# The last low-weight products of two chunks run on the two row halves of TensorE

## The diff under test

For queries, keys, values, gates and shared up, the four products that need all 128 rows run first for both chunks of a pair (`whole`). The fifth product, high part of the last 64 columns with the low weights, runs over 64 rows only: for the first chunk on rows 0 to 63, for the second on rows 64 to 127. For the second chunk the high part is copied by ScalarE into the upper 64 partitions (`xt[LOW, 3]` in attention, `x3dup` in shared up). In attention, a pair is two successive chunks; in shared up, it is the gate and the up half of one chunk. The first chunk of group 3 of shared up keeps the five products.

```diff
+def whole(xt, blocks, cols, tok):
+    for a, b in ((0, 0), (0, 1), (1, 0), (2, 2)):
+        yield xt[:, a, tok], blocks[:, b, cols]
...
-        xt = sa("xt", [P, 3, GN], F32R)
+        xt = sa("xt", [P, 4, GN], F32R)
...
+        with nc.sbuf_tensor("x3dup", [P, 2, GN], F32R) as x3dup:
+            pass
...
+        TOP, LOW = slice(0, D1), slice(D1, P)
...
-                act.activation(xt[0:D1, 2, :], bank[1][0:D1, :], ACT.Copy).then_inc(s_hi, 1)
+                act.activation(xt[TOP, 2, :], bank[1][TOP, :], ACT.Copy).then_inc(s_hi, 1)
+                act.wait_ge(s_hi, 3 * g + 2)
+                act.activation(xt[LOW, 3, :], xt[TOP, 2, :].bitcast(F32), ACT.Copy).then_inc(s_hi, 1)
...
+            def double(g):
+                act.wait_ge(s_hi3, 2 * g + 2)
+                if g >= 2:
+                    act.wait_ge(s_sgu, HTILES * (g - 1))
+                act.activation(x3dup[LOW, g % 2, :], x3t[TOP, 2, g * GN:(g + 1) * GN].bitcast(F32),
+                               ACT.Copy).then_inc(s_dup, 1)
...
+            double(0)
             logits(0)
...
             shared(0, 5, HTILES)
+            double(1)
...
+            double(2)
             shared(2, 0, HTILES)
...
+            double(3)
             shared(3, 0, 1)
...
             def keys_queries(g, pair):
...
-                    for k, (x, w) in enumerate(pieces(xt, wqk, slice(m * P, (m + 1) * P), slice(0, GN))):
+                    for k, (x, w) in enumerate(whole(xt, wqk, slice(m * P, (m + 1) * P), slice(0, GN))):
                         if m == 0 and k in (2, 3):
                             pe.wait_ge(s_lo, 2 * g + k - 1)
-                        mm = pe.matmul(bank[2 + m % 2][:, :], w, x, start=k == 0, stop=k == 4)
-                    mm.then_inc(s_proj, 1)
+                        pe.matmul(bank[2 + m % 2][:, :], w, x, start=k == 0, stop=False)
+                if pair == 0:
+                    pe.wait_ge(s_hi, 3 * g + 3)
+                for odd, r in enumerate((TOP, LOW)):
+                    m = 2 * pair + odd
+                    pe.matmul(bank[2 + odd][:, :], wqk[r, 3, m * P:(m + 1) * P], xt[r, 2 + odd, :], start=False,
+                              stop=True).then_inc(s_proj, 1)
...
             def values_gates(g):
...
-                    for k, (x, w) in enumerate(pieces(xt, wvg, slice(0, 448), slice(t * P, (t + 1) * P))):
-                        mm = pe.matmul(bank[2 + t % 2][:, 0:448], x, w, start=k == 0, stop=k == 4)
-                    mm.then_inc(s_proj, 1)
+                    for k, (x, w) in enumerate(whole(xt, wvg, slice(0, 448), slice(t * P, (t + 1) * P))):
+                        pe.matmul(bank[2 + t % 2][:, 0:448], x, w, start=k == 0, stop=False)
+                    if t % 2 == 0:
+                        continue
+                    for odd, r in enumerate((TOP, LOW)):
+                        n = t - 1 + odd
+                        pe.matmul(bank[2 + odd][:, 0:448], xt[r, 2 + odd, n * P:(n + 1) * P], wvg[r, 3, :],
+                                  start=False, stop=True).then_inc(s_proj, 1)
...
             def shared_up(g, m):
...
+                halves = g < GROUPS - 1 or m > 0
                 for k in range(2):
                     c = EXPERTS * CHUNK + k * SHARED + m * P
-                    for n, (x, w) in enumerate(pieces(x3t, wgu, slice(c, c + P), bass.ds(g * GN, GN))):
+                    for n, (x, w) in enumerate((whole if halves else pieces)(x3t, wgu, slice(c, c + P),
+                                                                             bass.ds(g * GN, GN))):
                         mm = pe.matmul(bank[2 + 2 * (m % 2) + k][:, :], w, x, start=n == 0, stop=n == 4)
+                if halves:
+                    if m < 2:
+                        pe.wait_ge(s_dup, g + 1)
+                    for k, (r, x) in enumerate(((TOP, x3t[TOP, 2, g * GN:(g + 1) * GN]), (LOW, x3dup[LOW, g % 2, :]))):
+                        c = EXPERTS * CHUNK + k * SHARED + m * P
+                        mm = pe.matmul(bank[2 + 2 * (m % 2) + k][:, :], wgu[r, 3, c:c + P], x, start=False, stop=True)
                 mm.then_inc(s_sgu, 1)
```

More of the change, by code:

```diff
@@ L210, in tower @@
         s_hi = sem("s_hi")
+        s_dup = sem("s_dup")
         s_lo = sem("s_lo")
@@ L724, in low @@
             def low(g):
-                dve.wait_ge(s_hi, 2 * g + 1)
+                dve.wait_ge(s_hi, 3 * g + 1)
                 dve.tensor_tensor(xt[:, 1, :], bank[0][:, :], xt[:, 0, :].bitcast(F32), ALU.subtract).then_inc(s_lo, 1)
-                dve.wait_ge(s_hi, 2 * g + 2)
+                dve.wait_ge(s_hi, 3 * g + 2)
                 dve.tensor_tensor(xt[D1:P, 2, :], bank[1][0:D1, :], xt[0:D1, 2, :].bitcast(F32),
@@ L1083, in embed @@
                 wait(pe, s_lo, 2 * g)
+                wait(pe, s_hi, 3 * g)
                 for t in range(GT):
@@ L1148, in keys_queries @@
                 if pair == 0:
-                    pe.wait_ge(s_hi, 2 * g + 1)
+                    pe.wait_ge(s_hi, 3 * g + 1)
                 for m in (2 * pair, 2 * pair + 1):
```

## The program it belongs to

```python
h = layernorm(conv3 | conv5 | conv7 of one_hot(ids)) * gamma + beta
x = layernorm(h)
q, k, v = elu(x @ Wq) + 1, elu(x @ Wk) + 1, x @ Wv           # 192 -> 256 each
S_t = S_{t-1} + k_t v_t^T;  z_t = z_{t-1} + k_t               # causal, per head
h = h + (concat(q_t S_t / max(q_t z_t, 1e-6)) @ Wo) * sigmoid(x @ Wg)
x = layernorm(h)
gates, idx = top2(softmax(x @ router))                        # normalized to sum 1
routed = sum over top2 of gate * (silu(x @ w_gate[e]) * (x @ w_up[e])) @ w_down[e]
shared = (silu(x @ ws_gate) * (x @ ws_up)) @ ws_down          # 192 -> 768 -> 192
alpha = sigmoid(x @ sg_w + sg_b)
h = h + alpha * shared + (1 - alpha) * routed
```

## Baseline

| what | before |
|---|---|
| median of 3 runs | 336.48 us (333.54 to 338.31) |
| the profiled execution's own time | 335.99 us |
| its span | 334.2 us |
| mean granted TensorE clock | 0.956 |
| TensorE busy | 285.7 us (86%) |
| VectorE busy | 196.7 us (59%) |
| ScalarE busy | 150.4 us (45%) |
| GpSimd busy | 135.9 us (41%) |
| chain that ended last, by engine | PE 58%, DVE 13%, issue 9%, POOL 7%, DMA 6%, ACT 3% |
| chain, first group | PE L1159 from 23.59 us for 2.59 us, then ACT emb L502 from 27.29 us |

### Its profile

One profiled execution on the slowest core, in us unless ns is written; L12 is line 12 of the kernel. 1 busy time (PEld: TensorE's weight loads), 2 busy tenths in 40 slices (PEclk: granted clock), 3 DMA queues, 4 the chain that ended last, 5 costly groups with the idle time before them and its releaser, 6 DMA issues.

```text
span 334.2 us, 5780 instructions
## 1 busy us (share of the span) xinstructions
PE 285.7 (86%) x1702; PEld 251.8 (75%) x1703; DVE 196.7 (59%) x526; ACT 150.4 (45%) x355; POOL 135.9 (41%) x149
## 2 busy tenths in 40 slices
PE   1668998987897999999599999498799799899990
PEld 1646887867785887777488988398798799898890
DVE  2756669789678865776846232054555556552485
ACT  3238875754574576138012022025465565554240
POOL 0701551472339262011457777101533543545142
PEclk9999999995998999999699999789999999999996
DMA  6999150013003105000112222311422422211692
GB/s 180 237 214 210 37 166 1 3 47 94 0 0 97 47 2 208 5 2 0 48 49 71 79 76 82 97 36 37 130 81 75 116 84 83 85 49 60 183 320 89
DMA packets 25164, 29.07 MB, mean 87 GB/s; under 512 B 3175, under 2 KB 21178, under 8 KB 25142
## 3 DMA queue, kind: packets, MB, share of 16 engines
q1 hardware_dynamic: 21624, 21.72, 24.9%
q0 software_dynamic: 3408, 7.00, 6.1%
q10 hardware_dynamic: 110, 0.08, 0.1%
HBM read 16.36 MB, written 12.42 MB: 86 GB/s over the span
## 4 chain that ended last, share of the span: by engine, by line
PE 58%; DVE 13%; issue 9%; POOL 7%; DMA 6%; ACT 3%; SPq 2%; DVEq 0%; POOLq 0%; ACTq 0%
PE bank L1359 11%; PE bank L1225 8%; PE bank L1377 7%; PE bank L1169 4%; POOL sorted_x L462 4%; PE bank L1121 4%; PE bank L1159 3%; PE bank L1179 3%; PE bank L1243 3%; DMA wgu<-routed 3%; PE bank L1110 2%; POOL rstd L396 2%; PE bank L1140 2%; PE bank L1198 1%; PE bank L1347 1%
## 5 line engine op out<-in xcount | busy, mean ns | idle before, releaser
L471 POOL DMA_INDIRECT routed<-ys,dest x39 | 37.9, 972 | 61.9 <-ACT ys L651 31.5
L1225 PE MATMUL bank<-x3t,wgu 128*128 128x512 f32 x240 | 59.9, 406 | 0.0
L1225 PEld LDWEIGHTS bank<-x3t,wgu 128*128 128x128 f32 x240 | 45.7, 193 | 10.3
L606 ACT ACTIVATE sg<-bank 128x512 f32<-128x512 f32 x24 | 14.3, 598 | 63.0 <-PE bank L1225 62.9
L396 POOL TENSOR_TENSOR rstd<-var_eps,half_neg 128x4 f32<-128x4 f32 (+1 forms) x12 | 13.1, 1088 | 63.0 <-DVE var_eps L698 62.9
L462 POOL DMA_INDIRECT sorted_x<-x,pos x32 | 31.7, 992 | 16.2 <-issue 15.9
L1243 PE MATMUL bank<-wsdn,hid 128*128 128x192 f32 x192 | 34.6, 340 | 0.0
L799 DVE TENSOR_TENSOR hid<-bank,sg 128x512 f32<-128x512 f32 x24 | 16.5, 689 | 30.1 <-ACT sg L606 26.2
L1243 PEld LDWEIGHTS bank<-wsdn,hid 128*128 128x128 f32 x192 | 33.6, 201 | 0.5
L1028 DVE TENSOR_TENSOR hs<-bank,sgs 128x192 f32<-128x192 f32 x39 | 13.9, 357 | 25.4 <-ACT sgs L644 24.8
L409 POOL TENSOR_TENSOR wgu<-stage,wgu 128x768 f32 (+1 forms) x12 | 23.9, 2006 | 6.6 <-ACT wgu L566 6.6
(11 more groups left out here) (156 smaller groups left out, 535.8 us busy)
## 6 DMA issues: line engine op xcount, KB each, us to landing
stage<-w_gu_dram SPq DMA_DIRECT2D x12, 384.0 KB, 3.2
sorted_x<-zero SPq DMA_DIRECT2D x1, 3763.5 KB, 24.8
xs<-sorted_x SPq DMA_DIRECT2D x39, 96.5 KB, 2.2
wgu<-routed SPq DMA_DIRECT2D x8, 384.0 KB, 6.6
stage<-w_dn_dram SPq DMA_DIRECT2D x4, 384.0 KB, 4.7
out_dram<-h SPq DMA_DIRECT2D x16, 96.0 KB, 2.1
ids<-windows_dram SPq DMA_DIRECT2D x4, 198.0 KB
routed<-ys,dest POOLq DMA_INDIRECT x39
```

What stands on the lines that cost most here:

```text
L471: pool.indirect_dma_start(out=routed, out_offset=bass.IndirectOffsetOnAxis(ap=dest[:, odd, j:j + 1].bitcast(U32), axis=0), in_=ys[:, odd, ...
L1225: mm = pe.matmul(bank[2 + 2 * (m % 2) + k][:, :], w, x, start=n == 0, stop=n == 4)
```

## Timing with the edit

New time over old: 1.0418, so slower.

| what | before | after |
|---|---|---|
| median | 335.85 us (4 runs, 333.54 to 338.31) | 348.43 us (4 runs, 348.04 to 351.39) |
| ratio, 95% interval | | 1.0418 [1.0370, 1.0466] |
| the profiled execution's own time | 335.99 us | 348.42 us |
| its span | 334.2 us | 346.7 us |
| mean granted TensorE clock | 0.956 | 0.961 |

What follows compares the result with a forecast made beforehand. The prediction took TensorE waiting for ScalarE to empty jointly released attention banks as the main cost: 336.5 + 5.5 - 0.8 + 0.3 = 341.5 us, forecast as 340.5 since slack may take a part; range 335 to 345 us.

Steps and rivals of the forecast that it cites:

- the saving of 0.15 us for each pair's two 64-row products: Each pair of chunks: its last two 64-row products run nearly side by side, saving 0.15 us a pair.
- The 0.11 us a product: Price of a 64-row product: eight on alternating halves took 0.90 us, 0.11 each, against 0.234 for a full product.
- The attention term: Attention groups: the next pair waits for its bank; net of the saving, 1.9 us in the first, 1.2 in three others: +5.5.
- the right price for emptying a chunk (1.09 and 0.67 us): Attention: ScalarE empties a key or query chunk in 1.09 us, a value chunk in 0.67; the next pair waits that long.
- work between the pairs: Attention: products between the pairs (denominators, embedding, spread) hide some of the wait for banks; no separate size given.
- the -0.8 us for group 0 of shared up: Shared up, group 0, on the path: five chunks save 0.15 us each, -0.8 us; nothing lost by the release.
- The +0.3 us for the copies: Extra copies to the upper 64 partitions add perhaps 0.3 us.
- groups 1 and 2 of shared up are off the path: Shared up, groups 1 and 2: run under the scatter, for which TensorE waits 4.9 us anyway, so they save nothing.

## Review

### Why the prediction named the right cause and the wrong size

The change made the kernel slower, 348.43 us against 335.85, ratio 1.0418 [1.0370, 1.0466]. The main cause is the release of the banks in attention. Before, ScalarE emptied one bank while TensorE filled the other. With the 64-row products of both chunks put at the end of the pair, both banks are released together, ScalarE has no bank of the pair to empty while TensorE computes it, and TensorE then waits for ScalarE. TensorE's waits for ScalarE at queries, keys, values, gates and the output products rose from 0.8 to 9.1 us. With the same 64-row products put between the two chunks, so that the banks are released apart, the kernel took 338.08 us; with them at the end of the pair, and shared up as before in both, 347.24 us. The difference, 9.2 us, is the place alone. Putting full 128-row products at the end of the pair, with no 64-row product, cost 7.3 us by itself (342.59 against 335.33 us, ratio 1.0233 [1.0103, 1.0363]); there the first bank is still released one product, 0.23 us, early. The clock is not the cause: the mean granted clock was 0.956 before and 0.961 after, and group 1, at 1.00 in both, lost 2.82 us.

Point by point:

- The prediction forecast slower, from this mechanism, with 340.5 us and a range of 335 to 345. The direction and the mechanism held; the time lies 3.4 us above the range.
- The step that failed most is the saving of 0.15 us for each pair's two 64-row products: it is a cost. The two do start together, but the two changes between 128 and 64 rows cost 0.38 us; a pair costs 0.12 us more than two full products in attention group 1 and 0.15 us more in shared up (2.48 against 2.335 us a chunk). The 0.11 us a product was read from a row of eight 64-row products in succession, which has no such change inside, and whose products are 256 or 128 columns wide where the new ones have 512 or 448, so that row does not price them (durations in ns, least, median and most; first and last start; shapes):

```profile
L1110 PE MATMUL bank<-qphi,kphi x128: 268/324/481, 31.4 to 123.7; 64*128 64x256 f32 x64, 64*128 64x128 f32 x64
```

- The attention term, 1.9 us in the first group and 1.2 us in each other, +5.5 us in all, was net of that saving, 2.4 us for 16 pairs; so it set 7.9 us for the later release. The change in attention alone lost 11.9 us: 2.75 with the banks released apart, and 9.2 more by the place of the products. Of the 6.4 us missed, 5.1 are then the saving that was a cost, and 1.3 the release, set too small. The profiled execution with the banks released apart also had a stretch of group 0 at the lower clock (granted clock 0.86, 1.00 before), behind a wait of 3.38 us ahead of the first changed product; with 0.12 us a pair, 1.9 us in all, in place of the 2.75, the parts are 4.3 and 2.1 us. The four groups lost 2.46, 2.82, 1.40 and 4.85 us, 11.53 us together. In group 1 the waits were 0.65 us before the second key pair, 0.76 before the second value pair and 0.75 before the output products, 2.16 us, where the prediction allowed 1.8 without its saving. It had the right price for emptying a chunk (1.09 and 0.67 us) and let work between the pairs hide a little too much of it.
- Group 3 lost most since the later release also met other work, which the prediction did not count. The first VectorE instruction on its keys began 3.67 us after the group's first product, 2.56 before, and so fell beside GpSimd's subtracts for the low weights: it took 1.50 us, and 0.69 before. With the rest of that chain, the broadcast of the reciprocals started 7.87 us after the group's first product, and 5.98 before. TensorE stood still for it for 3.37 us, 2.13 before, and the value products behind it ran partly at the lower clock, 1.2 GHz; over the whole group the granted clock was 0.90 after and 0.94 before. With the banks released apart that instruction took 0.69 us again, and the group 29.52 us, 0.58 more than before. In group 2 the same VectorE instructions had stood beside GpSimd's already, and the first took 1.48 us instead of 2.24; the wait for the reciprocals fell from 3.31 to 2.75 us and the granted clock rose from 0.89 to 0.95. So part of the delay was absorbed there, +1.40 us, by luck of where these instructions met.
- So the -0.8 us for group 0 of shared up has the wrong sign for each chunk: with shared up alone changed the kernel took 335.72 us, ratio 1.0040 [0.9998, 1.0083], no gain. That it lost nothing that can be told from none either is luck: ScalarE's new copy put GpSimd's next subtracts behind a VectorE instruction that had stood beside them, which took 0.29 us instead of 1.48, and TensorE's wait ahead of the expert counts fell from 3.6 to 2.4 us. The +0.3 us for the copies was measured by no run alone.
- That groups 1 and 2 of shared up are off the path held: from the expert counts to the first row transposes of the rounds 52.26 us passed before and 52.18 after, and TensorE waited for the scattered rows 4.9 us before and 5.2 after. Behind those transposes, where group 3 stands, the profiled execution was 0.67 us longer.

On the changes between row heights, the Trainium skill, page TensorEngine Tiling (Array Packing), section Tiling Modes, under Key Properties, states that a change of the tiling mode, unlike a change of the tile, drains TensorE. The trace agrees: the two changes together cost 0.38 us, and the two halves start in the same hundredth of a microsecond.

On VectorE beside GpSimd, the Trainium skill, page SBUF — State Buffer, section SBUF: two separate sides, states that the two engines share a pair of ports that one instruction holds to its end, when the VectorE instruction has two inputs in SBUF and the GpSimd one reads SBUF. The trace agrees with it as far as it goes: in group 3 VectorE's first instruction began 0.87 us into a stretch of three GpSimd subtracts and took 1.50 us, not 0.69.

```profile
109.18 6.26 POOL L420 TENSOR_TENSOR wgu<-stage,wgu 128x768 fp32r<-128x768 f32 x3
...
110.05 1.50 DVE L759 SCALAR_TENSOR_TENSOR kphi<-ex,xp 128x512 f32<-128x512 f32 x1 [1.25 <-ACT ex L529]
```

The same instruction in the kernel before:

```profile
101.11 0.69 DVE L734 SCALAR_TENSOR_TENSOR kphi<-ex,xp 128x512 f32<-128x512 f32 x1
```

What stays open: the release alone (7.3 us, 3.5 to 12.2 by its interval) and the 64-row pairs alone (2.75 us, 1.3 to 5.4) sum to 10.0 us, and both together in attention cost 11.9 (9.2 to 16.5). The difference lies within these intervals. The waits, 6.6 us in the one and 9.1 after the change, go in its direction, with the early first bank as a likely reason, but a kernel with full products and both banks released in the same instant was not run.

### What to carry to other kernels

Where two buffers alternate between a producer and a consumer, joining the ends of two chunks takes the overlap away; count when each buffer is released, not only how much the producer computes. Price products on part of the rows together with the changes into and out of them, and from a row of the same width: a single pair between full products here paid 0.38 us for two changes to save 0.23. If such a pair must be joined, let it end one chunk and begin the next: here that cost 2.75 us instead of 11.9.

### What was not expected of the hardware

Two 64-row products on different row halves start in the same hundredth of a microsecond and each is recorded with 0.49 us, as a full product behind such a change is (0.50 us). Yet a chunk of eight 128-row products with one such pair took 2.48 us, 0.38 us more than nine full products at 0.234 us each, and the profile names no engine that TensorE waits for there. The first bank of keys in attention group 3, released about a microsecond later, moved a VectorE instruction beside GpSimd's work and so from 0.69 to 1.50 us.
